# The split of the next tile's embeddings at steps 16, 17, 19 and 20, and a second CIN layer whose stationary operand is W1

## The edit

The four steps of a tile at which the next tile's embeddings are split (0: ScalarE high part, 1: VectorE rest, 2: ScalarE middle part, 3: VectorE low part) become 16, 17, 19 and 20 (KT is 7); before, they were 19, 19, 20 and 20. In the second layer, W1 becomes the stationary operand and g the moving one; the high and low parts of g stand side by side in one tile. z2 comes out with its maps on the partitions, is stored so, and the tower reads it without a transpose.

```diff
-                g_hi.append(sb(f"g_hi{s}", [128, GJ, TILE], f32r, room))
-                g_lo.append(sb(f"g_lo{s}", [128, GJ, TILE], f32r, room))
+            g = [sb(f"g{s}", [128, GJ, 2, TILE], f32r, room) for s in range(2)]
...
-        PARTS_AT = (3 * KT - 2, 3 * KT - 2, 3 * KT - 1, 3 * KT - 1)
+        PARTS_AT = (2 * KT + 2, 2 * KT + 3, 2 * KT + 5, 2 * KT + 6)
...
-                sp.dma_start(z2_dram[bass.ds(row, TILE), :], z2_sb[s][:, :]).then_inc(z2_saved[s], 16)
+                sp.dma_start(z2_dram[:, bass.ds(row, TILE)], z2_sb[s][:, :]).then_inc(z2_saved[s], 16)
...
-                nc.tensor.matmul(p_z2[:, 0:2 * HID], g_hi[s][:, j, :], w1[:, j, :], start=(j == 0), stop=False)
+                nc.tensor.matmul(p_z2[:, 0:2 * TILE], w1[:, j, 0:HID], g[s][:, j, :, :].rearrange("p a b -> p (a b)"), start=(j == 0),
+                                 stop=False)
...
-                mm = nc.tensor.matmul(p_z2[:, 0:HID], g_lo[s][:, j, :], w1[:, j, 0:HID], start=False,
+                mm = nc.tensor.matmul(p_z2[:, 0:TILE], w1[:, j, HID:2 * HID], g[s][:, j, 0, :], start=False,
                                       stop=(j == FIELDS - 1))
...
-            def z2_transposed(n):
-                pe.wait_ge(block_in[n % 2], 64 * (n // 2 + 1))
-
-                ge(pe, zt_l, n)
-                for i in range(NT):
-                    last = nc.tensor.transpose(p_x1[:, i * HID:(i + 1) * HID], z2_raw[n % 2][:, i, :], ident[:, :])
-                last.then_inc(zt_mm, 1)
...
-                nc.scalar.copy(g_view(g_hi[s], c, h), g_bank_view()).then_inc(g_h, 1)
+                nc.scalar.copy(g_view(s, 0, c, h), g_bank_view()).then_inc(g_h, 1)
...
-                nc.scalar.copy(z2_hi[:, :], p_x1[:, :]).then_inc(zt_h, 1)
+                nc.scalar.copy(z2_hi[:, :], z2_raw[n % 2]).then_inc(zt_h, 1)
```

More of the change, by code:

```diff
@@ L133, in cin_tower_kernel @@
         with ExitStack() as room:
-            g_hi, g_lo = [], []
-            for s in range(2):
-                g_hi.append(sb(f"g_hi{s}", [128, GJ, TILE], f32r, room))
-                g_lo.append(sb(f"g_lo{s}", [128, GJ, TILE], f32r, room))
+            g = [sb(f"g{s}", [128, GJ, 2, TILE], f32r, room) for s in range(2)]
         with ExitStack() as room:
@@ L159, in cin_tower_kernel @@
             t_top1d = sb("t_top1d", [DENSE_ROWS, H1], fp32, room)
-            top2_hi = sb("top2_hi", [128, H1 // 128, H2], f32r, room)
-            top2_lo = sb("top2_lo", [128, H1 // 128, H2], f32r, room)
-            h1_f = [sb("h1_f0", [128, BLOCK], fp32, room)]
             top1_hi = sb("top1_hi", [128, 2, H1], f32r, room)
@@ L166, in cin_tower_kernel @@
             top1d = sb("top1d", [DENSE_ROWS, H1], f32r, room)
+            top2_hi = sb("top2_hi", [128, H1 // 128, H2], f32r, room)
+            top2_lo = sb("top2_lo", [128, H1 // 128, H2], f32r, room)
+            h1_f = [sb(f"h1_f{s}", [128, BLOCK], fp32, room) for s in range(2)]
             z1_hi.append(sb("z1_hi1", [128, BLOCK], f32r, room))
             z1_lo.append(sb("z1_lo1", [128, BLOCK], f32r, room))
-            h1_f.append(sb("h1_f1", [128, BLOCK], fp32, room))
             h1_lo += [sb(f"h1_lo{m}", [128, BLOCK], f32r, room) for m in range(2, 4)]
-        z2_raw = [e[:, :, :].rearrange("p f d -> p (f d)")[:, 0:BLOCK].rearrange("p (n h) -> p n h", h=HID) for e in emb]
+        z2_raw = [e[:, :, :].rearrange("p f d -> p (f d)")[:, 0:BLOCK] for e in emb]
         y_w, y_hi, y_lo = x1[:, :], xt_hi[:, :, :].rearrange("p n h -> p (n h)"), xt_lo[:, :, :].rearrange("p n h -> p (n h)")
@@ L175, in cin_tower_kernel @@
         small_dram = nc.dram_tensor("small_dram", [BATCH, NS * DIM], fp32, kind="Internal").ap()
-        z2_dram = nc.dram_tensor("z2_dram", [BATCH, HID], fp32, kind="Internal").ap()
+        z2_dram = nc.dram_tensor("z2_dram", [HID, BATCH], fp32, kind="Internal").ap()
         p_sum = [pb(f"p_sum{s}", [128, COLS]) for s in range(2)]
@@ L215, in cin_tower_kernel @@
         gate = sem("gate")
-        zt_mm, zt_h, zt_l = sem("zt_mm"), sem("zt_h"), sem("zt_l")
+        zt_h, zt_l = sem("zt_h"), sem("zt_l")
         h1_mm, h1_relu, h1_h, h1_l = sem("h1_mm"), sem("h1_relu"), sem("h1_h"), sem("h1_l")
@@ L249, in et_bank, with g_view @@
             return p_et[r].rearrange("p (d g b) -> p d g b", d=DR, b=EIGHT)
-        def g_view(buf, c, h):
+        def g_view(s, part, c, h):
             b = 32 * c + 16 * h
-            return buf[:, :, b:b + 16].rearrange("p j (r m) -> p j r m", r=2)
+            return g[s][:, :, part, b:b + 16].rearrange("p j (r m) -> p j r m", r=2)
         def g_bank_view():
@@ L343, in save_z1 @@
                 row = row_of(t) if t[0] is None else sp.snap(row_of(t))
-                for part, g in ((0, g_hi[s]), (1, g_lo[s])):
-                    sp.dma_start(z1_dram[part, :, bass.ds(row, TILE)], g[:, FIELDS, :].bitcast(fp32)).then_inc(z1_saved[s], 16)
+                for part in range(2):
+                    sp.dma_start(z1_dram[part, :, bass.ds(row, TILE)], g[s][:, FIELDS, part, :].bitcast(fp32)).then_inc(z1_saved[s], 16)
             def save_z2(t, s):
@@ L356, in load_block @@
                                  (z1_lo[s][:, :].bitcast(fp32), z1_dram[1, :, cols]),
-                                 (z2_raw[s], z2_dram[cols, :].rearrange("(t p) h -> p t h", p=TILE)),
+                                 (z2_raw[s], z2_dram[:, cols]),
                                  (t_dense[s][:, :], dense_t[:, cols])):
@@ L638, in _ @@
             h1_banks = [p_sum[0][:, :], p_sum[1][:, :], p_misc[:, :], p_xt[:, :, :].rearrange("p n h -> p (n h)")]
-            def z2_transposed(n):
-                pe.wait_ge(block_in[n % 2], 64 * (n // 2 + 1))
-                ge(pe, zt_l, n)
-                for i in range(NT):
-                    last = nc.tensor.transpose(p_x1[:, i * HID:(i + 1) * HID], z2_raw[n % 2][:, i, :], ident[:, :])
-                last.then_inc(zt_mm, 1)
             def layer1(n, m, halves=(0, 1)):
                 s = n % 2
+                if 0 in halves:
+                    pe.wait_ge(block_in[s], 64 * (n // 2 + 1))
                 ms = slice(m * 128, (m + 1) * 128)
@@ L699, in _ @@
             x1_transposed(q)
-            z2_transposed(0)
             pe.wait_ge(top_ready, TOP1_READY)
@@ L712, in _ @@
             layer1(0, 3)
-            z2_transposed(1)
             pe.wait_ge(g_l, 2 * q)
@@ L727, in _ @@
                     layer1(n, m)
-                if n + 1 < BLOCKS:
-                    z2_transposed(n + 1)
                 layer3(n - 1)
@@ L856, in z2_parts @@
             def z2_parts(n):
-                act.wait_ge(zt_mm, n + 1)
+                act.wait_ge(block_in[n % 2], 64 * (n // 2 + 1))
                 ge(act, h1_mm, 4 * n)
-                nc.scalar.copy(z2_hi[:, :], p_x1[:, :]).then_inc(zt_h, 1)
+                nc.scalar.copy(z2_hi[:, :], z2_raw[n % 2]).then_inc(zt_h, 1)
             def layer1_out(n, m):
@@ L1031, in g_low @@
                 dve.wait_ge(g_h, n)
-                nc.vector.tensor_tensor(g_view(g_lo[s], c, h), g_bank_view(), g_view(g_hi[s], c, h),
+                nc.vector.tensor_tensor(g_view(s, 1, c, h), g_bank_view(), g_view(s, 0, c, h),
                                         ALU.subtract).then_inc(g_l, 1)
@@ L1120, in z2_parts @@
                 dve.wait_ge(zt_h, n + 1)
-                nc.vector.tensor_tensor(z2_lo[:, :], p_x1[:, :], z2_hi[:, :], ALU.subtract).then_inc(zt_l, 1)
+                nc.vector.tensor_tensor(z2_lo[:, :], z2_raw[n % 2], z2_hi[:, :], ALU.subtract).then_inc(zt_l, 1)
             def layer1_low(n, m):
```

## What the kernel has to compute

```python
x = x_emb                                    # (B, 39, 16)
for W in (W0, W1):                           # 128 maps each
    inter = (x[:, :, None, :] * x_emb[:, None, :, :]).reshape(B, last * F, D)
    x = jnp.einsum('bid,hi->bhd', inter, W)
    outs.append(x.sum(axis=-1))              # z1, z2: (B, 128)
h = jnp.concatenate([z1, z2, dense_ctx], axis=1)
h = relu(h @ W_top1 + b_top1); h = relu(h @ W_top2 + b_top2); y = h @ W_top3
```

## Baseline

| | us |
|---|---|
| time, median of 3 | 859.51 (858.66 to 861.37) |
| the profiled execution's own time | 858.49 |
| its span | 856.7 |
| TensorE busy with matmuls | 792.1 (92%) |
| VectorE busy | 697.8 (81%) |
| ScalarE busy | 602.0 (70%) |
| GpSimd busy, all of it the 528 gathers | 558.7 (65%) |
| idle of TensorE ahead of the first product (L486) that ended with `x1_leaves` (L767) | 25.4 |
| the chain that ended last: TensorE, VectorE, ScalarE | 82%, 8%, 5% |

### One profiled run, no edit

How to read it: one execution, slowest core, us unless ns; L and a number is a source line. 1 busy time by engine, 2 the same in 40 slices (tenths; PEclk the granted TensorE clock), 3 DMA queues, 4 the chain that set the end, 5 groups by cost and what they waited for, 6 DMA issues and landing times.

```text
span 856.7 us, 18727 instructions
## 1 busy us (share of the span) xinstructions
PE 792.1 (92%) x5936; PEld 665.1 (78%) x5936; DVE 697.8 (81%) x1141; ACT 602.0 (70%) x1110; POOL 558.7 (65%) x532
## 2 busy tenths in 40 slices
PE   3965889999999999999999999999999999999998
PEld 2753668788888888888888888878787878888886
DVE  3884989898989898989898888888898989798343
ACT  3534767777868787777777777777777777786464
POOL 7777877777777777777777777777777775000000
PEclk9786989999999999999999999999999999999999
DMA  6002112121211121111111111111111211014310
GB/s 234 8 15 47 27 18 36 19 35 21 32 20 33 21 33 21 27 25 27 24 27 25 27 27 27 27 25 30 22 33 19 33 19 29 13 27 126 91 46 0
DMA packets 111268, 29.91 MB, mean 35 GB/s; under 512 B 90761, under 2 KB 108919, under 8 KB 111104
## 3 DMA queue, kind: packets, MB, share of 16 engines
q1 hardware_dynamic: 94342, 25.16, 13.0%
q0 software_dynamic: 16896, 4.36, 5.1%
HBM read 15.28 MB, written 3.94 MB: 22 GB/s over the span
## 4 chain that ended last, share of the span: by engine, by line
PE 82%; DVE 8%; ACT 5%; issue 2%; DMA 1%; SPq 0%; ACTq 0%
PE p_x L486 10%; PE p_x L488 10%; PE p_x L487 10%; PE p_z L535 8%; PE p_sum L471 6%; PE p_sum L473 6%; PE p_g L525 5%; PE p_z L538 4%; PE p_g L526 4%; PE p_g L527 4%; PE p_xt L510 3%; DVE resid L998 2%; ACT parts L753 2%; DVE hot L937 1%; PE p_x L490 1%
## 5 line engine op out<-in xcount | busy, mean ns | idle before, releaser
L445 POOL DMA_INDIRECT emb<-in_tbl,ids x528 | 558.4, 1058 | 162.9 <-issue 160.6
L1023 DVE TENSOR_TENSOR sq_lo<-sq,sq_hi 128x512 fp32r<-128x512 f32 x384 | 265.8, 700 | 48.3 <-ACT sq L745 36.7
L745 ACT ACTIVATE sq<-p_sum 128x512 f32<-128x512 f32 (+1 forms) x448 | 272.3, 615 | 41.5 <-PE p_sum L473 40.7
L486 PE MATMUL p_x<-sq_hi,v_hi 128*128 128x512 f32 x384 | 181.9, 474 | 28.0 <-ACT x L767 25.4
L487 PE MATMUL p_x<-sq_hi,v_lo 128*128 128x512 f32 x384 | 152.8, 398 | 0.0
L488 PE MATMUL p_x<-sq_lo,v_hi 128*128 128x512 f32 x384 | 152.6, 397 | 0.0
L744 ACT ACTIVATE sq_hi<-p_sum 128x512 fp32r<-128x512 f32 x192 | 119.3, 621 | 41.6 <-PE p_sum L473 40.9
L777 ACT CAST g_hi<-p_g 128x640 fp32r<-128x640 f32 x128 | 91.1, 712 | 73.4 <-PE p_g L527 73.4
L1013 DVE CAST sq_hi<-sq 128x512 fp32r<-128x512 f32 (+1 forms) x256 | 124.8, 488 | 21.4 <-ACT sq L745 19.1
L471 PE MATMUL p_sum<-emb_t,sel 117*128 117x256 bf16 x448 | 127.3, 284 | 1.4 <-DVE emb_t L1042 0.9
L538 PE MATMUL p_z<-w,g_lo 128*128 128x128 f32 x624 | 126.7, 261 | 0.0
(11 more groups left out here) (134 smaller groups left out, 1088.3 us busy)
## 6 DMA issues: line engine op xcount, KB each, us to landing
bd<-en SPq DMA_DIRECT2D x512, 19.5 KB
emb<-in_tbl,ids POOLq DMA_INDIRECT x528
r_w<-in_w1t SPq DMA_DIRECT2D x1, 2496.0 KB
z_dram<-g_hi SPq DMA_DIRECT2D x16, 64.0 KB, 1.8
z_dram<-g_lo SPq DMA_DIRECT2D x16, 64.0 KB, 1.7
z_dram<-z_sb SPq DMA_DIRECT2D x16, 64.0 KB, 1.5
t_top<-in_top SPq DMA_DIRECT2D x2, 512.0 KB, 4.4
z_hi<-z_dram SPq DMA_DIRECT2D x4, 256.0 KB, 3.4
```

What stands on the lines that cost most here:

```text
L445: nc.gpsimd.indirect_dma_start(out=emb[s][:, f, :], out_offset=None, in_=tables[f], in_offset=bass.IndirectOffsetOnAxis(ap=ids_sb[s][:, f: ...
L486: nc.tensor.matmul(p_x1[:, :], v_hi[:, k, :], sq_hi[slot][:, :], start=(k == 0), stop=False)
L745: nc.scalar.activation(sq[slot][0:rows, :], p_sum[step % 2][0:rows, :], ACT.Square).then_inc(sq_done, 1)
L1023: nc.vector.tensor_tensor(sq_lo[slot][:, :], sq[slot][:, :], sq_hi[slot][:, :], ALU.subtract).then_inc(lo_done, 1)
```

## Expected

TensorE bounds the tiles, but GpSimd's gathers, next in line, were to cap the gain: 3.3 us slack, 1.5 us last stall, about 1.7 us transposes, less about 1 us, give 5.5 us: 859.5 becomes 854 us, range 848 to 859.5.

## Timing with the edit

The edit saved 1.7% of the run time.

The kernel after takes 844.73 us (844.45 to 845.31, four runs), the kernel before, beside it, 859.68 us: a ratio of 0.9825 (0.9808 to 0.9842). The direction was right, but 15 us were gained where 5.5 were forecast, and 844.73 lies outside the range.

A forecast was written before the change was run, and what follows sets the result against it.

The forecast's parts named there:

- The stall goes: At the split, steps 19 and 20: TensorE's 1.50 us idle per tile ends; over 15 tiles this would be 22 us.
- The gathers become the bound: After the first tiles, ScalarE waits for GpSimd's gathers at step 16 and TensorE idles there; the 22 us aren't expected.
- The gathers keep their pace: GpSimd's 528 gathers stay 1.36 us apart, 44.9 us for a tile's 33; nothing in the change speeds one up.
- slack: Last split moves from 726.9 to no earlier than 723.6 us; only 3.3 us can be drawn, in the first tiles.
- What stood behind the last gather: From the last gather to the kernel's end: 3.3, 1.5 and about 1.7 us gained, about 1 us lost, 5.5 us in sum.
- the loss: At step 16, a held ScalarE also holds the squares behind it; costs about 1 us.
- the last stall: In the last tile, behind whose split no gather stands, TensorE's stall goes: 1.5 us gained.
- the transposes: In the tower, four transposes of 0.44 us each go: about 1.7 us gained.
- The second layer's form counts as zero in the loop, the tower gains 1.7 us: Second layer keeps its number of matmuls, columns and weight loads, so zero; tower saves about 1.7 us of transposes.
- Landing: After the last gather at 721.83 us, its data takes an estimated 1.8 us to land, about 723.6.
- The strongest way to a slower end: Gathers land some 5 us after issue or slow down; step 16's wait outweighs the stall: 863 us; chance of slower 0.06.

## Looking back

### Why the prediction was wrong

The kernel became 15 us faster because one stall of TensorE per tile went (25.4 us in all), up to the next bound, GpSimd's gathers; and because these gathers themselves took 7.5 us less than before, which the prediction had ruled out.

**The stall goes (right).** Ahead of each chunk that followed a split, TensorE stood idle 1.5 us, since ScalarE waited for VectorE in the split and then copied, before it let the products out. With the split at steps 16, 17, 19 and 20 that idle time, 25.4 us in all, is gone from the trace. With the four split steps alone moved, the kernel takes 845.06 us; with them put back and the second layer's new form kept, 858.14 us. So the moved steps are the cause of the gain in the loop.

**The gathers become the bound (right, but for where TensorE then waits).** The chain that ended last is GpSimd's gathers for 65% of the span, where it was TensorE for 82%. TensorE now waits 14.9 us in the run at the transpose of the embeddings, some steps behind a late split, and not at step 16 itself, where the prediction had put the idle time. With 30 gathers per tile instead of 33 the kernel after falls to 831.88 us, and the kernel before stays at 858.65 us (one run each): the bound is new, it costs 12.9 us, and it is why 25.4 us of stalls gave 12.6 us in the loop. With 30 gathers the last copy of products starts 25.2 us earlier than in the kernel before.

**The gathers keep their pace (wrong; this is the step that failed).** The prediction took the 44.9 us in which 33 gathers ran as GpSimd's own speed, and said that nothing in the change speeds a gather up. So it let only 3.3 us of slack be drawn, and the last gather end at 721.83 us. It ended at 714.33 us. A gather that nothing meets takes 0.94 us and the next follows after 0.30 us, which makes about 41.1 us for 33 of them; the rest of a settled tile, 3.6 us before and 2.9 us after, is nearly all holds: gathers that started while VectorE subtracted one SBUF tile from another, and that ended only 0.82 us after that instruction. 116 gathers were held so at the commonest of these subtractions (the one that forms the low parts of the squares) before, and 90 after, 34.8 and 25.6 us; all that gathers took beyond 0.94 us fell by 7.7 us. An added subtraction with both sources in SBUF held every gather that started within it (29 of 29), the same with a PSUM source none (0 of 29).

The profile before had a sign of it. From the third tile on, the copy that opened a split started 10.27 to 10.33 us after the end of the last gather it needed, in every tile: two streams that are independent and only happen to be equally fast would drift apart. The gathers kept step with VectorE's pattern of the tile. The likely reason is that a hold sets a gather's end by VectorE's instruction and with it the start of the next ones; no run tests this alone. In the kernel with only the second layer changed, that distance is 9.0 us from the third tile on, again with 33 gathers per 44.65 us tile. Where the tile became shorter, the same 33 gathers had fewer holds (44.0 us, 2.9 us of holds). In the kernel after with 30 gathers per tile, GpSimd at first ran 32 gathers per 42.97 us tile. That a shorter tile has fewer holds is what these traces show; why it has fewer stays open. Nor can the time be had by adding holds up: an added subtraction that made 8.9 us of new holds changed the total by 1.5 us only, since other holds went.

**What stood behind the last gather (right, but for the loss).** From the end of the last gather to the end of the span the kernel before takes 134.9 us and the kernel after 128.4 us: 6.5 us, where 5.5 were forecast from the slack, the last stall, the transposes and a loss of 1 us. The slack was 3.5 us (forecast 3.3): the last split's copy could have started at 726.94 us before, 5.1 us after the last gather's end, and starts 1.6 us after it now. From those two points to the last copy of products it is 61.0 and 59.4 us, which is the last stall of 1.5 us and leaves nothing of the loss of 1 us. The tower gave 1.4 us (forecast 1.7). With the 7.5 us of the gathers themselves this is the 14.0 us between the spans. The term missing in the sum is the 7.5 us.

**The second layer's form counts as zero in the loop, the tower gains 1.7 us (right; the second a little high).** The matmuls of z2 take 291 and 262 ns in the mean after, 291 and 261 before, and with this form alone the loop ended at the same time within 0.2 us. From the last copy of products to the end it is 1.4 us shorter, in that kernel as in the kernel after.

**Landing (right).** In the middle of the run the split's copy starts 1.4 to 1.6 us after the end of the last gather that it waits for; 1.8 us had been estimated. The strongest way to a slower end, 5 us of landing, did not come.

### What to carry to other kernels

An engine that issues without a pause and runs as fast as the tiles may be paced by them: before its rate is taken as a limit, look at the spread of its single durations and at whether its lead over its consumer stays constant. Then ask what lengthens the long ones. When a step that alternates between two in-order engines stalls both, put its turns one step or more apart, and then look for the next bound in the stream that feeds it; leaving out a tenth of that stream, in both kernels, prices the bound directly.

### What the runs showed of the hardware that was not expected

A VectorE subtraction with both sources in SBUF holds a gather that starts behind it, from a sharp point on. In all eight traces, take the subtraction that forms the low parts of the squares (`sq_lo`, 0.69 us long): of the gathers that started 0.1 to 0.5 us after its start every one was held, 670 of 670, and of the 80 that started 0.07 to 0.1 us after it, too. Of the 523 that started up to 0.03 us after it none was held; there VectorE's instruction took longer, 0.74 us in the mean. The other way round there is almost nothing: 1446 of these subtractions started 0.1 to 0.9 us after a gather (with no other gather starting just behind them), and none took over 0.70 us. Timeline of GpSimd and VectorE in the kernel after:

```profile
274.90 0.94 POOL L441 DMA_INDIRECT emb<-in_tbl,ids  x1 [0.30 <-issue]
274.93 0.69 DVE L1024 TENSOR_TENSOR xt_lo<-p_xt,xt_hi 128x512 fp32r<-128x512 f32 x1
275.54 0.56 DVE L1000 CAST sq_hi<-sq 128x512 fp32r<-128x512 f32 x1
276.13 0.75 DVE L1010 TENSOR_TENSOR sq_lo<-sq,sq_hi 128x512 fp32r<-128x512 f32 x1
276.15 0.94 POOL L441 DMA_INDIRECT emb<-in_tbl,ids  x1 [0.30 <-issue]
...
635.85 0.80 DVE L987 TENSOR_TENSOR parts<-resid,parts 128x624 bf16<-128x624 f32 x1
635.99 1.48 POOL L441 DMA_INDIRECT emb<-in_tbl,ids  x1 [0.30 <-issue]
```

At 276.15 the gather came 0.02 us after `sq_lo`, kept its 0.94 us, and `sq_lo` took 0.75 us instead of 0.69. At 635.99 it came 0.14 us after a subtraction and took 1.48 us: it ends 0.82 us after that instruction's end at 636.65. The subtractions that read PSUM (`g` from `p_g`, `xt_lo` from `p_xt`) never held a gather in that way.

The Trainium skill states such a rule in "SBUF — State Buffer", section "Who interferes with whom": a VectorE instruction with two SBUF inputs contends with a GpSimd instruction that reads SBUF, since its second input comes through a read interface that both share. The Trainium skill says on the same page, section "SBUF: two separate sides", that whichever of the two starts first has the shared ports for its whole instruction. The 29 of 29 held gathers with the added SBUF subtraction, against 0 of 29 with the PSUM one, agree with both for a VectorE instruction that comes first. For a gather that comes first, these traces do not agree with the second: the subtraction lost some 0.05 us at most, and not the 0.94 us of the gather.
